# A limit on the result scatters under way in a two-layer mixture-of-experts kernel

**Profiler page.** How to read it: one execution, slowest core, us unless ns; L and a number is a source line. 1 busy time by engine, 2 the same in 40 slices (tenths; PEclk the granted TensorE clock), 3 DMA queues, 4 the chain that set the end, 5 groups by cost and what they waited for, 6 DMA issues and landing times.

```text
span 511.7 us, 9910 instructions
## 1 busy us (share of the span) xinstructions
PE 406.5 (79%) x2384; PEld 330.9 (65%) x2384; DVE 325.3 (64%) x1252; ACT 205.5 (40%) x650; POOL 288.2 (56%) x296
## 2 busy tenths in 40 slices
PE   2979683603799999938999999988989899999900
PEld 1547442602599999925688888766668788888800
DVE  4897684650288878831167867588377677677626
ACT  2211214100477777721545445533234455555400
POOL 2316767776077777771116676655137777776620
PEclk9995785555899999978999988997599899999955
DMA  6991111211434344114420111111413353332158
GB/s 164 316 322 46 47 49 53 73 52 52 94 102 115 107 110 110 55 52 128 125 83 27 38 41 40 38 42 33 99 39 83 85 142 94 101 100 64 48 189 324
DMA packets 48268, 49.65 MB, mean 97 GB/s; under 512 B 8747, under 2 KB 37366, under 8 KB 48086
## 3 DMA queue, kind: packets, MB, share of 16 engines
q1 hardware_dynamic: 38422, 30.04, 21.6%
q0 software_dynamic: 8640, 17.84, 10.5%
q10 hardware_dynamic: 1152, 1.14, 0.6%
HBM read 27.86 MB, written 21.12 MB: 96 GB/s over the span
## 4 chain that ended last, share of the span: by engine, by line
PE 59%; DMA 21%; DVE 8%; issue 5%; POOL 4%; SPq 1%; ACTq 1%; ACT 1%; POOLq 0%; DVEq 0%
PE banks L1130 48%; DMA regions<-parts,pos 15%; PE banks L1134 7%; PE banks L1211 3%; DMA parts<-results 3%; POOL regions L448 2%; POOL results L486 1%; DMA regions<-first_w,pos 1%; DMA results<-stream,y_dest 1%; DVE parts L716 1%; SPq L370 1%; DMA xpow<-in_fside_BxS 1%; DVE stream L935 1%; POOL rstd L475 0%; DVE state_lo L1005 0%
## 5 line engine op out<-in xcount | busy, mean ns | idle before, releaser
L486 POOL DMA_INDIRECT results<-stream,y_dest x142 | 136.1, 958 | 77.5 <-DVE stream L935 52.5
L448 POOL DMA_INDIRECT regions<-parts,pos x64 | 65.8, 1028 | 42.7 <-DMA regions<-parts,pos 21.6
L448 POOL DMA_INDIRECT regions<-first_w,pos x64 | 62.5, 976 | 33.0 <-ACT hT L593 19.8
L593 ACT ACTIVATE hT<-banks,pcol 128x32 f32<-128x32 f32 x128 | 36.8, 287 | 58.4 <-PE banks L1130 57.8
L576 ACT COPY act_col<-banks 128x256 f32<-128x256 f32 x146 | 54.0, 370 | 11.1 <-PE banks L1134 10.6
L1130 PEld LDWEIGHTS banks<-hT,wh 128*128 128x128 f32 x256 | 42.7, 200 | 23.2 <-ACT hT L593 18.4
L1134 PE MATMUL banks<-const_sb,act_row 128*128 128x128 f32 x292 | 56.7, 276 | 0.0
L1012 DVE TENSOR_TENSOR act_row<-silu_row,banks 128x256 f32<-128x256 f32 x75 | 31.5, 421 | 37.7 <-ACT silu_row L647 32.3
L647 ACT ACTIVATE silu_row<-banks 128x256 f32<-128x256 f32 x75 | 28.8, 383 | 66.2 <-PE banks L1130 66.2
L1134 PEld LDWEIGHTS banks<-const_sb,act_row 128*128 128x128 f32 x292 | 41.6, 143 | 19.3 <-issue 2.2
L1130 PE MATMUL banks<-hT,wh 128*128 128x32 f32 x256 | 50.9, 282 | 1.1 <-ACT hT L593 1.1
(11 more groups left out here) (182 smaller groups left out, 846.1 us busy)
## 6 DMA issues: line engine op xcount, KB each, us to landing
parts<-results SPq DMA_DIRECT2D x16, 512.0 KB, 4.1
hT<-regions SPq DMA_DIRECT2D x71, 65.0 KB, 1.8
wgu<-regions SPq DMA_DIRECT2D x71, 65.0 KB, 1.9
results<-stream,y_dest POOLq DMA_INDIRECT x142, 2.3
base<-in_x SPq DMA_DIRECT2D x12, 128.0 KB, 3.2
regions<-const_sb SPq DMA_DIRECT2D x18, 65.0 KB, 3.2
first_w<-in_L_ffn_W SPq DMA_DIRECT2D x1, 1024.0 KB, 7.0
first_w<-in_L_ffn_W SPq DMA_DIRECT2D x2, 512.0 KB, 8.8
```

The costliest lines, as they stand in the source:

```text
L448: pool.indirect_dma_start(regions[layer], bass.IndirectOffsetOnAxis(ap=poss[layer][q][:, t, k:k + 1], axis=0), hrows[layer][:, q, t, k, :] ...
L486: pool.indirect_dma_start(results[layer], bass.IndirectOffsetOnAxis(ap=y_dest[:, s:s + 1], axis=0), y_row[:, s, :], None).then_inc(results ...
L593: nc.scalar.activation(hT[:, hcols(n, step_col(s), B)], rnn_ps[:, p, step_col(s):step_col(s) + B], ACT.Tanh, bias=pcol[:, ROW_CB:ROW_CB + ...
```

**Old kernel.**

| what | value |
|---|---|
| time, median of 3 runs | 513.46 us (509.69 to 513.56) |
| the profiled execution: time, span | 513.46 us, 511.7 us |
| PE busy | 406.5 us (79%) |
| DVE, POOL, ACT busy | 325.3, 288.2, 205.5 us |
| result scatters on POOL (L486) | 142, 136.1 us busy, 958 ns each |
| region scatters on POOL (L448) | 128, 128.3 us busy |

**Task.**

```python
def _L0_ffn_ref(x, Wg, bg, W1, b1, W2, b2):      # 8 experts, the best 2 of each token
    probs = jax.nn.softmax((x @ Wg + bg) / TEMP, axis=-1)
    vals, idx = jax.lax.top_k(probs, K)
    ...
    h = jax.nn.gelu(jnp.einsum('bsd,edh->besh', x, W1) + b1[None, :, None, :], approximate=False)
    out = jnp.einsum('besh,ehd->besd', h, W2) + b2[None, :, None, :]
    return jnp.einsum('bse,besd->bsd', gates, out)

def _L1_ffn_ref(x, ...):                          # top 2 of 8 experts, and a shared expert
    out = _swiglu(xf, sWg, sWu, sWd)
    for e in range(NUM_EXPERTS):
        out = out + w[:, e:e + 1] * _swiglu(xf, Wg[e], Wu[e], Wd[e])

x = x + _L0_ffn_ref(_L0_cond_ref(...), ...)       # a polynomial condition, then the first layer
x = x + _L1_ffn_ref(_L1_cond_ref(x, ...), ...)    # a recurrence of 128 steps, then the second layer
```

**Modification.** Ahead of the wait for its result, each result scatter gets a wait for the landing of an earlier one: of the one two before it, or of the one just before it for the first sixteen of the second layer. The two first of the first layer and the first of the second have no such wait. Nothing else is changed.

```diff
             def send_result(layer, r):
 
                 s = r % OUT_RING
+                under_way = 1 if layer and r in SCATTER_AT else 2
+                if r >= under_way:
+                    last = r - under_way
+                    pool.wait_ge(results_out[last % OUT_RING],
+                                 16 * (earlier(layer, last % OUT_RING, OUT_RING) + last // OUT_RING + 1))
                 pool.wait_ge(y_ready[layer], layer * SHARED_SLOTS + r + 1)
```

**Forecast.** GpSimd's issue rate was taken to bound the first layer, where the change acts. 513.46 us before, plus 2.5 for the first layer and 0.2 for the last few scatters, gave 516.2 us; predicted 516, range 511 to 521 us.

**Effect.** Run time went up by 4.9%.

The change makes the kernel slower: 538.49 us (533.45 to 544.38, 10 runs) against 513.17 us, a ratio of 1.0489 with a 95% interval of 1.0446 to 1.0532. That is 25 us where 2.7 were forecast. The execution whose trace is read here took 541.07 us, with a span of 539.3 us (511.7 before).

The account below looks back on a forecast made before the run.

Parts of the forecast that it names:

- GpSimd's rate of 1.264 us for a scatter: First layer: 71 result scatters start in 70 steps of 1.264 us; whatever lengthens a step adds to the end 70 times.
- a scatter starts again some 0.26 us after the landing: Read from the region scatters, already two under way: 2.66 us for two, 2.40 the landing and 0.26 the restart.
- 35 pairs of scatters: First layer: landing of 2.3 us costs 1 us over 35 pairs, 2.4 us costs 4.6 us; 2.5 us taken.
- the second layer loses at most 2 us in its first sixteen slots: Results alternating with region scatters cost at most 2 us by 414.78 us, made up since GpSimd later idles 0.51 us per scatter.
- The strongest way to the other side: Second layer's start: freer DMA engines speed row loads, TensorE loses 6 us of stalls, 510 us or less; over 1% faster 0.08.

**Why the prediction was wrong.**

The main cause of the 25 us: the change makes GpSimd wait for landings that are mostly just in time (2.25 us in the median, for two steps of 1.264 us), but one in five of which takes 2.6 to 5.3 us, and GpSimd has no spare time to make such a delay good. In one execution the waits for landings cost 22.7 us of idle time beyond the usual 0.30 us ahead of each scatter, and the two layers' scatters took 13.8 and 8.0 us longer. With three scatters under way in place of two, and two in place of one in the first sixteen of the second layer, the kernel took 515.15 us, 0.6% over the kernel before, with 137 waits in place of 139. The two layers come to about 22 us in two traces of the change; the other 3 us of its 25 are not placed.

- That GpSimd's rate of 1.264 us for a scatter sets the end of the first layer was right. With the waits in the first layer alone its scatters took 101.64 us in place of 88.51, and the kernel 524.08 us in place of 512.69.
- That a scatter starts again some 0.26 us after the landing was right: one that waited for a landing of 3.82 us started 4.09 us after the start of the scatter that it waited for.
- The step that failed is the cost of the late landings, a term that the prediction left out: it reckoned with 35 pairs of scatters at one typical landing of 2.3 or 2.4 us, and took 2.5 us for the first layer. That layer lost 13.8 us. The typical pair cost nothing, less than forecast, since the median landing plus the restart just fits into the two steps of 2.53 us; nearly the whole cost is that of the late ones. The prediction quoted the largest landing that its view had, 4.1 us, and did not ask how often one comes. The trace of the kernel before held the answer: by the signals of its semaphores, 16 of the 71 landings of the first layer took more than 2.6 us. An estimate from these 71 landings, in which each scatter starts 1.264 us after the one before it, or 0.27 us after the landing of the one two before it if that is later, puts the layer at 102.2 us; 102.3 were measured (99.8 in a second trace). With the landing of the one three before it, the estimate is 90.3 us, and 91.3 were measured.
- That the second layer loses at most 2 us in its first sixteen slots, and makes them good, was wrong on both counts. With one result scatter under way there it lost 4.6 us by the last region scatter (4.3 and 5.6 us in two further traces with this limit), 3.0 of them in one pause of 3.31 us behind a landing of 5.3 us. GpSimd does idle 0.51 us ahead of each scatter late in that layer before the change, but only since 459 us; until then it works off a backlog from the first sixteen, at 1.26 us against VectorE's 1.47 us. With the waits the late landings use up this 0.21 us a slot, and the backlog stays at 8 to 12 us. VectorE gave its last result 108.2 us after the layer's first result scatter in both kernels, and GpSimd's last scatter started 10.8 us after it in place of 2.9. With the waits in the second layer alone the kernel took 523.39 us in place of 512.69.
- The strongest way to the other side, that the row loads gain from fewer scatters under way and TensorE loses less, was not seen: VectorE's last result, just named, came no earlier.
- The first trace of the change had another 7.5 us in the recurrence between the layers, which the prediction did not have. A second trace of the same kernel had 149.00 us there against 148.66 before, and the waits in one layer alone 149.08 and 148.15 us. It is not shown to belong to the change: the granted clock of TensorE was 0.78 in place of 0.93 in a stretch of 31 us of that execution.

What makes a landing late is settled in part. There are two kinds. In the kernel after, 19 of the 28 result scatters that took more than 2.6 us had one or two of their sixteen signals late and the rest in time, and an instruction packet was under way beside every one of the 19, against 12 of 114 that were not late; 4.3 us, the longest landing of the first layer, came where no rows were loaded. In the other nine more of the signals were late, all nine beside row loads. With the row loads from the 19th slot on left out of the second layer, the second kind did not occur where no rows were loaded, and the layer's scatters still took 116.69 us, 5.7 over the kernel before. So the row loads have a part, and not the main one. Adding instructions on SyncE brought only five small packets and left the first layer at 102.83 us, so that instruction packets cause the first kind stays argued from where they fall. The Trainium skill ("Runtime: NRT & Kernel Launch", section "Instruction fetch mechanics") says that an engine's sequencer fetches its instructions in blocks of 16 KiB over a DMA queue of its own; the 23 packets of 16 KB on one queue of kind "instruction" in this trace agree, while those on the other such queue were of 8 KB. It calls the cost of crossing such a block "mostly hidden"; no run here tests that for the engine that fetches, but result scatters with a single late signal beside such a packet landed up to 2.1 us over the median.

**What to carry to other kernels.**

A wait that is normally just met is priced by the spread of what it waits for and not by its median: take every landing from a trace of the kernel before, walk the chain of starts with them, and ask whether the engine that waits has idle time behind it to make the delay good. A plain sum of what the late ones run over the slack is too much (18.7 us here, in place of 13.8), since two late ones next to each other are waited for together. GpSimd had no spare time in the first layer, and in the second only what it needed for its backlog. One more transfer under way (three steps of 1.264 us, 3.79, in place of 2.53) took nearly the whole loss away.

**What the runs showed of the hardware.**

The profile counts packets that load instructions in the time of the 16 DMA engines that move the kernel's own data: one of 16 KB took 1.5 us of an engine, and of the sixteen signals of a scatter beside it fifteen came by 2.22 us and the last at 4.31. That the one causes the other is likely by the counts above, and not shown. In the first layer seven such packets came in 103 us. An indirect scatter of 128 rows costs GpSimd 0.96 us and 0.30 us to the next, with one wait ahead of it or with two, as long as they are met; a scatter that waits for a landing starts 0.27 us after it.
